# A selective-scan kernel: the next chunk's first drive in the common pattern, five copies and products in other states, and one state's decays made ahead in SBUF

**Profile.** The page is one execution under the profiler, slowest core; times in us unless marked ns, Lnnn a source line. Parts: engine busy times, 40 slices in busy tenths (PEclk is TensorE's granted clock), DMA queues, the critical chain, the costliest instruction groups (busy, mean ns, idle before and its releaser), DMA issues. The chain is left out here.

```text
span 417.4 us, 4870 instructions
## 1 busy us (share of the span) xinstructions
PE 358.4 (86%) x1402; PEld 206.9 (50%) x1402; DVE 355.2 (85%) x619; ACT 257.4 (62%) x456; POOL 244.5 (59%) x243
## 2 busy tenths in 40 slices
PE   1949979989998896858899979989898987999984
PEld 1314434433532344553455545645566765677863
DVE  5898898979899968689999999999988997555675
ACT  2466799657677667546666645446585785544672
POOL 6227988877699971049999848979951410003000
PEclk9969999999999999789999999999999999999999
DMA  6444343449033236001221272000000000000001
GB/s 170 119 151 146 132 153 107 152 139 184 8 127 115 66 113 166 6 0 49 75 79 50 103 156 70 3 0 0 2 0 1 27 0 2 26 1 2 2 0 50
DMA packets 19770, 28.68 MB, mean 69 GB/s; under 512 B 2400, under 2 KB 7328, under 8 KB 19744
## 3 DMA queue, kind: packets, MB, share of 16 engines
q1 hardware_dynamic: 19744, 28.38, 23.4%
HBM read 27.06 MB, written 1.31 MB: 68 GB/s over the span
## 5 line engine op out<-in xcount | busy, mean ns | idle before, releaser
L536 POOL TENSOR_TENSOR prod<-hs,c_all 128x512 f32<-128x512 f32 x128 | 161.4, 1285 | 37.9 <-DVE hs L1043 27.3
L1466 PE MATMUL ps<-prod,ident 128*128 128x512 f32 x256 | 122.9, 598 | 4.1 <-POOL prod L536 2.7
L726 ACT ACTIVATE ps<-delta,a_sb 128x512 f32<-128x512 f32 x128 | 87.7, 690 | 57.3 <-DVE hs L1043 56.6
L1043 DVE TENSOR_TENSOR_SCAN hs<-ps,state,dbu 128x512 f32<-128x512 f32 x64 | 78.3, 1266 | 4.5 <-issue 2.4
L497 POOL TENSOR_TENSOR rstd<-var_eps,minus_half 128x4 f32<-128x4 f32 (+1 forms) x15 | 17.1, 1143 | 110.4 <-DVE var_eps L909 102.4
L1043 DVE TENSOR_TENSOR_SCAN hs<-ps,dbu 128x512 f32<-128x512 f32 x64 | 74.4, 1205 | 4.7 <-ACT ps L726 4.5
L1466 PEld LDWEIGHTS ps<-prod,ident 128*128 128x128 f32 x256 | 47.1, 190 | 54.2 <-issue 32.9
L1026 DVE TENSOR_TENSOR dbu<-ps,du 128x512 f32<-128x512 f32 x100 | 64.7, 677 | 4.9 <-PE ps L1460 2.9
L1537 PE MATMUL ps<-w_sb,u 128*128 128x128 f32 x256 | 37.0, 290 | 10.5 <-DVE u L1116 10.3
L1460 PE MATMUL ps<-b,bsel 128*128 128x512 bf16 x64 | 24.8, 387 | 24.4 <-DVE dbu L1026 22.8
L1537 PEld LDWEIGHTS ps<-w_sb,u 128*128 128x128 f32 x256 | 33.9, 201 | 21.8 <-DVE u L1116 18.0
(11 more groups left out here) (145 smaller groups left out, 475.1 us busy)
## 6 DMA issues: line engine op xcount, KB each, us to landing
c_all<-bc_scratch SPq DMA_DIRECT2D x32, 512.0 KB, 3.7
b_rows<-bc_scratch SPq DMA_DIRECT2D x4, 1280.0 KB, 12.9
b_rows<-bc_scratch SPq DMA_DIRECT2D x4, 512.0 KB, 5.5
out_dram<-x_tok SPq DMA_DIRECT2D x4, 256.0 KB, 2.3
x_tok<-ttn_a_hidden_states_dram SPq DMA_DIRECT2D x2, 256.0 KB, 2.9
hs<-in_L_attn_a_conv_w_dram SPq DMA_DIRECT2D x1, 512.0 KB, 4.4
x_tok<-ttn_a_hidden_states_dram SPq DMA_DIRECT2D x1, 512.0 KB, 4.2
w_sb<-in_L_ffn_W_dram SPq DMA_DIRECT2D x2, 256.0 KB, 3.9
```

The costliest lines, as they stand in the source:

```text
L536: g.tensor_tensor(prod[:, sl, :], hs[:, sl, :], c_row, ALU.mult).then_inc(prod_ready, 1)
L726: s.activation(ps[:, DA + h, :], delta[:, b, h, c * CH:(c + 1) * CH], ACT.Exp, scale=a_sb[:, h, bass.ds(i * NPT + r, 1)]).then_inc(dA_read ...
L1043: v_.tensor_tensor_scan(hs[:, sl, :], ps[:, DA + h, :], dbu[:, sl, :], initial, ALU.mult, ALU.add)\
L1466: mm(ps[:, YY + h, :], ident[:, :], prod[:, (2 * r + h) % SLOTS, :], start=is0(i) and r == 0, stop=True, skip_group_check=True).then_inc(y ...
```

**Starting point.**

| | before |
|---|---|
| time, median of 3 | 420.67 us |
| the profiled execution's own time | 419.18 us |
| its span in the profile | 417.4 us |
| PE busy | 358.4 us (86%) |
| DVE (VectorE) busy | 355.2 us (85%) |
| ACT (ScalarE) busy | 257.4 us (62%) |
| POOL (GpSimd) busy | 244.5 us (59%) |
| granted TensorE clock, mean | 0.98 of full speed |

**Computes.**

```python
x_act = _silu(_causal_dwconv(x_in, conv_w))
x_db = jnp.einsum('ble,er->blr', x_act, W_x)        # dt_lr, Bm (16 states), Cm (16 states)
delta = softplus(jnp.einsum('blr,re->ble', dt_lr, W_dt) + b_dt)
def step(h, inp):
    d_t, B_t, C_t, u_t = inp
    dA = jnp.exp(d_t[..., None] * A)
    h = dA * h + (d_t * u_t)[..., None] * B_t[:, None, :]
    y = jnp.einsum('ben,bn->be', h, C_t)
    return (h, y)
y = (ys + u * Dp) * _silu(z)
x = x + residual + jnp.einsum('ble,ed->bld', y, W_out)
x = x + ffn(layernorm(x)); x = x + attention(layernorm(x)); x = x + ffn(layernorm(x))
```

**Modification.** The first drive of a chunk's successor in the same sequence is made in the last state, ahead of that state's scan, and TensorE makes the two first rows of B in the last two states. In state 19 the decays are made in SBUF right behind those of state 18, ahead of the silu, and those of state 20 wait for the scans of state 18. Copies of `z`, `x` and parts of the split of B move by a state, or into the feed-forward; the two products `du` of the second sequence move to state 25 and into the feed-forward.

```diff
 BESIDE = [
-    outs("z", 0) + [("x", 1, 0, 0), ("x1", 0, 2)],
-    [("x", 1, 0, 1), ("norm", 1, 0), ("root", 3), ("x1", 0, 4)],
+    [("z_out", 0, 0), ("x", 1, 0, 0), ("x1", 0, 2)],
+    [("z_out", 0, 1), ("x", 1, 0, 1), ("norm", 1, 0), ("root", 3), ("x1", 0, 4)],
...
-    [("x_out", 1, 1), ("z", 1, 0), ("z", 1, 1), ("xn", 1, 4, 6)],
-    [("silu", 1), ("root", 4), ("coef", 0)],
+    [("z", 1, 0), ("z", 1, 1), ("xn", 1, 4, 6)],
+    [("x_out", 1, 1), ("silu", 1), ("root", 4), ("coef", 0)],
...
-    [("b3_rest", 2)],
+    [("b3_rest", 2), ("du", 2)],
...
-    [("b3_low", 2)] + outs("z", 2) + [("z", 3, 0), ("du", 2)],
+    [("b3_low", 2)] + outs("z", 2) + [("z", 3, 0)],
...
-    [("b3_mid", 3), ("b3_sub", 3)],
-    [("b3_low", 3)],
+    [],
+    [("b3_mid", 3)],
 ]
+VISITS = (18,)
+        ahead = ebuf[:, :].rearrange("p (h t) -> p h t", t=CH)
+        def behind_visit(q, i, r):
+            return q * NST + i * NPT + r - 1 in VISITS
+        def decay_of(q, i, r, h):
+            return ahead[:, h, :] if behind_visit(q, i, r) else ps[:, DA + h, :]
 # GpSimd
+            pool.wait_ge(act_ready, FC)
+            delta_u(NCH + 1)
             normalise(2)
...
-                if m == 5:
-                    delta_u(NCH + 1)
 # ScalarE
+            def decays_ahead(q, n):
+                b, c = q // NCH, q % NCH
+                for h in range(EH):
+                    s.activation(ahead[:, h, :], delta[:, b, h, c * CH:(c + 1) * CH], ACT.Exp, scale=a_sb[:, h, n:n + 1]).then_inc(dA_ready, 1)
+            def decays_behind(q, n):
+                b, c = q // NCH, q % NCH
+                for h in range(EH):
+                    act.wait_ge(h_ready, q * STEPS + EH * (n - 2) + h + 1)
...
+                    s.activation(ps[:, DA + h, :], delta[:, b, h, c * CH:(c + 1) * CH], ACT.Exp, scale=a_sb[:, h, n:n + 1]).then_inc(dA_ready, 1)
...
-                    decays(q, n // NPT, n % NPT)
+                    m = q * NST + n
+                    if m - 2 in VISITS:
+                        decays_behind(q, n)
+                    elif m - 1 not in VISITS:
...
+                        decays(q, n // NPT, n % NPT)
+                    if m in VISITS:
+                        decays_ahead(q, n + 1)
...
+                elif n == 2:
+                    step("b3_low", NCH + 1)
 # VectorE
-                    v_.tensor_tensor_scan(hs[:, sl, :], ps[:, DA + h, :], dbu[:, sl, :], initial, ALU.mult, ALU.add)\
+                    v_.tensor_tensor_scan(hs[:, sl, :], decay_of(q, i, r, h), dbu[:, sl, :], initial, ALU.mult, ALU.add)\
...
-                if not (isinstance(i, int) and i * NPT + r == NST - 1):
+                if i * NPT + r < NST - 1:
                     drive(q, i + (r + 1) // NPT, (r + 1) % NPT)
+                elif q % NCH < NCH - 1:
+                    first_drive(q + 1)
...
-                if q < NCH - 1:
-                    first_drive(q + 1)
...
-                if m == NST - 1:
-                    first_drive(q + 1)
 # TensorE
-                if state_n != NST - 2 and state_n != NST - 1:
+                if state_n < NST - 2:
                     b_row(q, i + (r + 2) // NPT, (r + 2) % NPT)
-                if state_n == NST - 1 and q % NCH < NCH - 1:
+                elif q % NCH < NCH - 1:
                     pe.wait_ge(*b3_split(q + 1))
-                    b_row(q + 1, 0, 0)
+                    b_row(q + 1, 0, state_n - (NST - 2))
...
                     y_sum(NCH - 1, NST // NPT - 1, NPT - 1)
+                    step("b3_sub", NCH + 1)
...
                     b_row(NCH, 0, 0)
+                elif (n, j) == (9, 0):
+                    b_row(NCH, 0, 1)
```

More of the change, by code:

```diff
@@ L731, in decays, with state_copy @@
                         s.copy(state[:, bass.ds(i * (2 * NPT) + (2 * r + h - 2), 1)], hs[:, sl, CH - 1:CH])
+            def state_copy(j):
+                s.copy(state[:, j:j + 1], hs[:, j % SLOTS, CH - 1:CH])
+            def decays_ahead(q, n):
[6 more added lines that the diff above has]
+                    act.wait_ge(h_ready, q * STEPS + EH * (n - 2) + h + 1)
+                    if c == 0:
+                        state_copy(EH * (n - 2) + h)
+                    s.activation(ps[:, DA + h, :], delta[:, b, h, c * CH:(c + 1) * CH], ACT.Exp, scale=a_sb[:, h, n:n + 1]).then_inc(dA_ready, 1)
             def last_states(q):
@@ L807, in _ @@
                 for n in range(NST):
-                    decays(q, n // NPT, n % NPT)
+                    m = q * NST + n
+                    if m - 2 in VISITS:
+                        decays_behind(q, n)
+                    elif m - 1 not in VISITS:
+                        if m - 3 in VISITS and q % NCH == 0:
+                            act.wait_ge(h_ready, q * STEPS + EH * (n - 1))
+                            for h in range(EH):
+                                state_copy(EH * (n - 2) + h)
+                        decays(q, n // NPT, n % NPT)
+                    if m in VISITS:
+                        decays_ahead(q, n + 1)
                     if q and n == 0:
@@ L1476, in scan_state @@
                 state_n = i * NPT + r if isinstance(i, int) else None
[L1477 to L1480, removed]
+                if state_n == 0 and q == 0:
+                    pe.wait_ge(b3_ready, 1)
+                    b_row(q, 0, 0)
                     b_row(q, 0, 1)
-                if state_n == 0 and q % NCH:
-                    b_row(q, 0, 1)
-                if state_n != NST - 2 and state_n != NST - 1:
+                if state_n < NST - 2:
                     b_row(q, i + (r + 2) // NPT, (r + 2) % NPT)
-                if state_n == NST - 1 and q % NCH < NCH - 1:
+                elif q % NCH < NCH - 1:
                     pe.wait_ge(*b3_split(q + 1))
-                    b_row(q + 1, 0, 0)
+                    b_row(q + 1, 0, state_n - (NST - 2))
                 if q < NCH:
```

**Outcome.** Faster: a run takes 1.3% less time than it did.

The changed kernel takes 414.68 us (median of 5, 413.91 to 416.61) against 420.67 us before (median of 5, 418.45 to 421.17). The ratio is 0.9872, 95% interval 0.9835 to 0.991: faster by 0.9 to 1.65%.

The account below looks back on a forecast made before the run. VectorE was taken to set the pace through the scans, so its standstills count: 420.67 - 1.7 - 0.94 - 1.8 + 0.5 = 416.7 us, stated as 416.9 us, range 414.5 to 420.0.

Parts of the forecast that it names:

- the two products `du`: Second sequence: they fall on GpSimd's idle time or do not change its sum, 0.
- the moved copies: No term in the sum but 0.5 us in the feed-forward; 0.6 us ahead of the first silu if slower.
- border of chunks 0 and 1: VectorE idles 1.76 and 0.59 us; first gap goes, second row of B still queues on TensorE: 1.7 us gained.
- silu visit: Second visit, VectorE idle 2.43 us: scans of state 19 fill it, state 20's decays 0.6 us late; 1.8 us gained.
- border of chunks 2 and 3: VectorE's idle of 0.94 us there goes, all of it gained.
- its way to slower: SBUF scans beside GpSimd stretched 2.2 times, 3.0 us longer; borders gain only 0.94 us: 422.0 us; slower has chance 0.08.
- The end of the scan: First sequence: GpSimd works unpaused to 154.14 us and the gate needs its products; moving B's split gains nothing.
- its case for slower: The 422.0 us case of stretched SBUF scans and late rows of B, with 0.6 us for the copy ahead of the first silu.
- The 0.5 us charged for the moved copy in the feed-forward: The copy costs about 0.5 us where VectorE already waits for ScalarE's sine.
- its factor of 2.2: Stretch of the 1.52 us addition over a 0.65 us drive from PSUM, applied to both scans of state 19: 3.0 us.

**Why the prediction was right in direction and two thirds of the size.**

The main cause of the measured outcome: VectorE, which sets the pace through the scans, no longer stands still at the borders of the chunks of one sequence and during the second silu. With only these two parts in the kernel it took 415.85 us where the kernel before took 420.61 us and the whole change 414.98 us on the same chip: 4.8 of 5.6 us. By one trace of each, with 0.8 to 0.9 us set aside that goes with the clock (below), it is about 3.7 of 4.8 us. The other part of the outcome is the moved copies, with 0.8 to 1.2 us. The forecast was 416.9 us, 3.8 us less than before, in the range of 414.5 to 420.0 us; measured were 414.68 us, 6.0 us less, close to the lower end of the range.

Term by term, from the trace before and a trace of the changed kernel at the same mean granted clock (0.980 and 0.981), by how much earlier the scans begin:

| term | forecast | by the traces |
|---|---|---|
| copies of the first sequence, up to the scan of state 14 | 0 | 1.2 us |
| border of chunks 0 and 1 (to the scan of state 16) | 1.7 us | 1.3 us (1.22 to 2.54) |
| silu visit (to the scan of state 20) | 1.8 us | 1.5 us (2.54 to 4.05), of which 0.9 us is left at the scan of state 27 (3.48) |
| from state 20 over the end of the scan and the first feed-forward | -0.5 us | +0.3 us (4.05 to 4.32): 0.6 us lost by the scan of state 27, 0.8 us gained behind it, with the clock |
| border of chunks 2 and 3 | 0.94 us | 1.0 us (4.54 to 5.57 from state 44 to 48) |
| sum | 3.9 us | 5.6 us at the last scan (303.75 to 298.15 us), the 0.2 us between states 32 and 44 included; about 4.8 us without the clock |

The 0.8 us in the first feed-forward comes from no moved work but goes with the clock of that execution, so it is luck as far as the runs show; whether the change makes the better clock likelier was not tried. How much the lead over the kernel before grew from the scan of state 27 to the first scan of the second sequence follows the clock that was granted there, whatever part was put back: 0.8 to 0.9 us in four traces at 0.90 to 0.91 (the second of the whole change, and those with the borders put back, the copies put back, and borders and visit alone); 0.0 us with the visit put back, at 0.87 as in the kernel before; -1.2 and -1.05 us at 0.83 (the first of the whole change, and that with the split of B and the products `du` put back). The stretch in the kernel before, then in the first and second trace of the change (columns: stretch, length, busy us of PE, PEld, DVE, ACT and POOL, PEclk, DMA share, GB/s):

```profile
146.00:186.00 40.00, 31.55 (x126) 20.45 (x124) 29.20 (x67) 25.35 (x36) 13.49 (x15) 0.87 0.27 75
...
146.00:186.00 40.00, 30.80 (x121) 20.89 (x120) 29.94 (x67) 24.06 (x34) 14.30 (x17) 0.83 0.26 74
...
146.00:186.00 40.00, 28.89 (x129) 18.60 (x127) 31.78 (x70) 25.67 (x39) 16.27 (x21) 0.91 0.29 74
```

- The borders, where VectorE stood still 2.35 and 0.94 us and was to gain 1.7 and 0.94 us: right. Putting the first drives back behind the last state made the changed kernel 2.06 us slower by the medians (416.74 us). At the first border TensorE's rows of B do queue behind its convolutions, as forecast for the second of them, and 0.42 and 0.28 us of idle are left; another 0.30 us stands ahead of the first scan of the next chunk, whose decays ScalarE makes only then.
- The silu visit, where ScalarE is in two table loads and a silu, and VectorE's 2.43 us of idle were to go with the decays of state 19 ready in SBUF, less a wait of 0.6 us for those of state 20: right, and the size by two errors that partly met. Putting the decays of state 19 back in PSUM cost 1.55 us by the medians (416.23 us). That wait did not come, because the scans of state 19 themselves took 3.31 us instead of 2.46 us. This is the danger that the prediction named as its way to slower, a scan with both operands in SBUF beside GpSimd; it cost 0.85 us in the first trace (3.46 us and 1.0 us in the second) and not the 3.0 us of the estimate. The estimate took the stretch for a factor on both scans; in each trace only the scan that began while GpSimd's product was running was much stretched.
- The end of the scan, where taking the split of B off ScalarE was to gain nothing because the gate (the product with silu of z) needs GpSimd's products: the gate does follow GpSimd. VectorE's 1.90 us of idle ahead of the last scan is gone, and the gate began at 153.20 instead of 156.56 us, 3.36 us earlier, just as much as the scan of state 27 already was. With the split of B and the products `du` put back the kernel took 415.05 us, not told apart from 414.68 us. Of the two products `du`, which the prediction put at nothing, the one taken out of the second sequence's scan brought 0.2 us at the scan of state 41.
- The step that failed: the moved copies. The prediction put the copy of z and x in the first sequence into its sum with nothing, and into its case for slower with 0.6 us; it named no row of that stretch. There VectorE stood still twice for 1.17 us, ahead of the scans of states 2 and 6, because ScalarE was parked at a copy whose product TensorE had not finished. With the copy a state later, both went. Timeline of the kernel before:

```profile
32.08 0.59 ACT L624 COPY zs<-ps 128x512 f32<-128x512 f32 x1 [0.95 <-PE ps L1428]
...
48.66 0.59 ACT L624 COPY u<-ps 128x512 f32<-128x512 f32 x1 [2.24 <-PE ps L1422]
```

```profile
34.22 2.34 DVE L1043 TENSOR_TENSOR_SCAN hs<-ps,dbu 128x512 f32<-128x512 f32 x2 [1.17 <-ACT ps L726]
...
50.80 2.34 DVE L1043 TENSOR_TENSOR_SCAN hs<-ps,dbu 128x512 f32<-128x512 f32 x2 [1.17 <-ACT ps L726]
```

- The copies alone put back cost 1.35 us by the medians (416.03 us), but those runs scatter from 414.31 to 417.88 us: that the copies carry 1.2 us up to the scan of state 14, and 0.8 us at that of state 27 (against a kernel with borders and visit alone), is shown by the traces and only leaned towards by the times.
- The 0.5 us charged for the moved copy in the feed-forward: VectorE's wait for the sine grew from 0.70 to 1.04 us, and the addition behind it still began 3.28 us earlier (156.78 against 160.06 us), 0.08 us less than the gate. The charge was too high by 0.4 us there.
- Two slips in the working: its sum is 416.7 us, and it states 416.9 us without a reason; and its factor of 2.2 for an addition of 1.52 us holds over the 0.69 us of the addition that reads PSUM, not over the drive's 0.65 us (2.3), so its 3.0 us for the two scans would have been 3.3 us.

**What to carry to other kernels.**

When a change moves many small things, walk through every stretch that it touches and write down each standstill of the engine that sets the pace, the small moves included: a copy that an in-order engine reaches too early parks everything behind it. A gain made ahead of the pacing engine's later waits carried through to the end here because the next engine in line, GpSimd, followed it and did not lag behind. Before an operand is moved from PSUM to SBUF to break a wait for a bank, look at what GpSimd does in that time, and at which of the two will begin first. And when two traces are compared, see where the granted clock fell in each and not only its mean: here 0.8 us of a difference of 5.7 us lay in one stretch where the clock differed.

**What the runs showed of the hardware.**

A scan of VectorE with both tensors in SBUF and GpSimd's products lengthened each other: the two scans of state 19 took 3.31 us instead of 2.46 us, and GpSimd's two products behind them 3.40 us instead of 2.50 us. Taken one by one, the one that began second was lengthened (first changed trace, timeline in stretches that hold one of each):

```profile
101.34 1.29 POOL L546 TENSOR_TENSOR prod<-hs,c_all 128x512 f32<-128x512 f32 x1
101.58 2.14 DVE L1084 TENSOR_TENSOR_SCAN hs<-ebuf,state,dbu 128x512 f32<-128x512 f32 x1
...
103.64 1.25 DVE L1084 TENSOR_TENSOR_SCAN hs<-ebuf,state,dbu 128x512 f32<-128x512 f32 x1
103.79 2.17 POOL L546 TENSOR_TENSOR prod<-hs,c_all 128x512 f32<-128x512 f32 x1 [1.16 <-DVE hs L1084]
```

The first scan began 1.05 us before a product of GpSimd ended and took 2.14 us; the second began 0.15 us ahead of the next product and took 1.25 us, as with decays in PSUM, and that product took 2.17 us instead of 1.27 us. An addition with both operands in SBUF took 1.52 us before and 1.54 us after where the one from PSUM took 0.69 us; it too began while a product of GpSimd was running. The Trainium skill, GPSIMD Engine Reference, section 8 (Key points), says that GpSimd shares its SBUF interfaces with VectorE and contends with instructions that have two SBUF inputs; these rows agree. The Trainium skill, SBUF — State Buffer, section "SBUF: two separate sides", says that whichever starts first holds the port pair that the two engines share for its whole instruction and the other waits; these rows agree: the first scan ended 1.1 us after the product that it met, and the lengthened product 1.1 us after the scan that it met, little less than the 1.25 and 1.27 us that they take without it.

The granted clock moved the traces by as much as single parts of the change did. In the first trace of the changed kernel it fell twice in the first feed-forward, in the second trace once; in the kernel before it fell twice, the second time for less long. First and second changed trace (columns: stretch, length, busy us of PE, PEld, DVE, ACT and POOL, PEclk, DMA share, GB/s):

```profile
158.00:162.00 4.00, 1.16 (x8) 0.97 (x8) 3.63 (x15) 2.32 (x4) 1.38 (x1) 1.00 0.76 220
162.00:166.00 4.00, 3.07 (x7) 1.68 (x8) 2.29 (x5) 1.17 (x2) 1.30 (x1) 0.53 0.09 24
...
174.00:178.00 4.00, 2.24 (x11) 1.95 (x12) 3.41 (x7) 2.36 (x4) 3.56 (x7) 0.73 0.00 0
178.00:182.00 4.00, 4.00 (x19) 3.63 (x19) 2.52 (x5) 2.10 (x3) 0.00 (x0) 0.50 0.00 0
```

```profile
162.00:166.00 4.00, 3.18 (x7) 1.79 (x8) 2.15 (x4) 1.21 (x2) 1.44 (x1) 0.50 0.14 42
...
174.00:178.00 4.00, 2.50 (x17) 1.96 (x17) 3.37 (x7) 2.99 (x4) 2.95 (x6) 1.00 0.00 0
178.00:182.00 4.00, 2.02 (x14) 1.54 (x13) 3.82 (x14) 2.06 (x4) 0.21 (x1) 1.00 0.00 0
```

In the first trace TensorE had been busy 1.16 of the 4 us ahead of the first fall, to half the full clock (0.50 is 1.2 of 2.4 GHz). The second fall is the difference that the two traces show in this stretch: the scan of state 31 began at 145.13 and 145.02 us in them, and the first scan of the second sequence at 184.94 and 182.82 us, so 2.0 us were lost between. Why the second fall comes in some executions and not in others was not tried.
